# Reordering the last layers of an eight-core recommendation tower: A2 and O2 by column halves, T1 between them, T2 in two banks

## The chip, the cores and the metric

The kernel runs on all 8 cores of one Trainium2 chip, four on each die. Every core holds a copy of the same program and works on 64 of the 512 rows of the batch; the cores exchange nothing, but every core reads all the weights from the chip's memory. The metric is the device time in microseconds (us) of the slowest core. Before the change its median is 132.02 us over 3 runs (131.62 to 134.34).

## The reference

```python
e = stack([tbl_f[ids[:, f]] for f in range(8)], axis=1)          # 512 x 8 fields x 1024
t = tanh(relu(e[:, not_idx] @ Wn1 + bn1) @ Wn2 + bn2)            # two fields: N1, N2
iv = e with the fields not_idx replaced by t
and_out = relu(concat(pairs of iv) @ Wa1 + ba1) @ Wa2 + ba2      # two pairs: A1, A2
or_out  = relu(concat(pair  of iv) @ Wo1 + bo1) @ Wo2 + bo2      # one pair:  O1, O2
z = (sum of and_out + or_out + unpaired fields of iv) / count    # 512 x 1024
h = relu(concat(z, dense_ctx) @ W_top1 + b_top1)                 # 1024+16 -> 512: T1
y = relu(h @ W_top2 + b_top2) @ W_top3                           # 512 -> 256: T2, then 1
```

All tensors are fp32. N1, N2, A2 and O2 have 1024 x 1024 weights, A1 and O1 have 2048 x 1024.

## The kernel before

**Stream and units.** The weights come as one stream of 34.5 MiB, cut into "units" (list `UNITS`, L38 to L44): a layer, a first row tile of 128 rows, a number of row tiles, a first column and a number of columns. A full unit is 4 row tiles by 512 columns, 1 MiB; in SBUF each of the 128 partitions gets 8 KiB of it in one piece. The SyncE queue (SP) issues one DMA for each unit in the order of the list (L261) into a ring `w_raw` of 9 MiB. It waits on `unit_used` until the ring's place, and one of 16 semaphores, is free.

**Three passes over a unit.** The big layers are multiplied in the rounded fp32r format, with a correction. ScalarE rounds a unit into `w_hi` (`weights_hi`, L489), VectorE writes the remainder over the raw unit (`weights_lo`, L623), and TensorE multiplies with `w_hi` (`hi_pass`, L291), then with `w_lo` (`lo_pass`, L298). N1, N2 and A1 have a third pass for the remainder of the activations; O1, A2 and O2 have 64 rows of values and 64 rows of remainders stacked in the stationary operand instead. T1 and T2 are plain fp32 and are read from `w_raw` without rounding.

**The last layers.** A2 and O2 accumulate in the same sums: z is kept in three parts, columns 0 to 511 (`z_ps[0]`), 512 to 767 and 768 to 1023. When the last unit of a part is done, VectorE reads it out, scaled and with the unpaired fields added (`z_read_out`, L765); TensorE transposes it and adds the stacked halves (`z_transposes`, L445); ScalarE copies it to `z` (`z_copy`, L592). T1 (`t1_unit`, L436) needs z by row tiles: 0 to 3 come from part 0, tiles 4 and 5 from part 1, tiles 6 and 7 from part 2. The order of the stream and of all engines is written out by hand: all of A2 by rows, both column halves together; O2's first 512 columns; O2's columns 512 to 767; T1 tiles 0 to 3; O2's columns 768 to 1023; T1 tiles 4 to 7; T2. On TensorE, T1's tiles 4 and 5 run before the transposes of part 2, and tiles 6 and 7 after them. T2 (L471) writes its two column blocks into one bank of the sum memory; ScalarE reads both (L605) when all of T2 is done, and two small products give y (L476).

**The start.** VectorE computes the indices of the fields, loads eight of them into registers (L681 to L683), and then prepares the biases (`ex`, L687), which TensorE needs for the first products (L302).

Of the kernel before, what the change touches and what calls it, by code (L numbers as in the profile page):

```python
# [29 lines left out]
A2_PARTS = ((0, KH), (4, 2), (6, 2))  # L30
# [3 lines left out]
def by_rows(layer, parts):  # L34
# [3 lines left out]
UNITS = (by_rows("n1", HALVES) + by_rows("n2", HALVES) + by_rows("a1", QUARTERS) + by_rows("o1", QUARTERS)  # L38
         + by_rows("a2", A2_PARTS)
         + [("o2", k, 2, 0, BANK) for k in (0, 2, 4, 6)]  # L40
         + [("o2", 0, KH, BANK, BANK // 2), ("o2", KH, KH, BANK, BANK // 2)]
         + [("t1", 0, 2, 0, D1), ("t1", 2, 2, 0, D1)]
         + [("o2", k, n, BANK + BANK // 2, BANK // 2) for k, n in ((0, 4), (4, 2), (6, 2))]
         + [("t1", 4, 2, 0, D1), ("t1", 6, 1, 0, D1), ("t1", 7, 1, 0, D1), ("t2", 0, 2, 0, D2), ("t2", 2, 2, 0, D2)])  # L44
# [6 lines left out]
U_Z = (U_O2 + 3, U_O2 + 5, SPLIT[-1])  # L51
# [5 lines left out]
TOP_AT = 20  # L57

# [56 lines left out]
def program(nc, table, ints, consts, extras, top, stream, out):  # L115
    V = table.shape[0]

    with ExitStack() as ctx:  # L118
# [95 lines left out]
        h2_ps = [acc[1][:, BANK + f * R:BANK + f * R + R] for f in range(D2 // P)]  # L214
# [62 lines left out]
        def _(pe):  # L277
# [95 lines left out]
            for i in range(8):  # L373
                u, q, b = U_O1 + i, i // 2, i % 2
                pe.wait_ge(slot_hi, 9 + q % 2)
                pe.wait_ge(slot_lo, 9 + q % 2)
                xs = both_of(or1[:, q % 2], q // 2 * KH)
                hi_pass(u, bank(1, b), xs)
                lo_pass(u, bank(1, b), xs, q == 3).then_inc(unit_used, 1)
# [15 lines left out]
            for u in range(U_A2, U_O2):  # L395
                _, k0, tiles, c0, _ = UNITS[u]
                pe.wait_ge(and_hi, k0 // KH + 1)
                pe.wait_ge(and_lo, k0 // KH + 1)
                xs = both_of(and2, k0)
                if c0 == 0:  # L400
                    hi_pass(u, z_ps[0], xs)
                    lo_pass(u, z_ps[0], xs).then_inc(unit_used, 1)
                else:

                    if k0 == 0:
                        pe.wait_ge(o1_rows, 1)
                        pe.matmul(z_ps[2], sel[:, SEL_Z, :], ex[:, BANK + BANK // 2:H], start=True, stop=False)
                    pe.wait_ge(hi_set, split_no(u) + 1)
                    for i in range(2 * tiles):
                        at = HI_AT[u] + i * BANK // 2  # L410
                        pe.matmul(z_ps[1 + i % 2], xs(i // 2), w_hi[:, at:at + BANK // 2], start=False, stop=False)
                    pe.wait_ge(lo_set, split_no(u) + 1)
                    for i in range(2 * tiles):
                        at = RAW_AT[u] + i * BANK // 2
                        ins = pe.matmul(z_ps[1 + i % 2], xs(i // 2), w_lo[:, at:at + BANK // 2], start=False, stop=False)
                    ins.then_inc(unit_used, 1)
                if u in (U_A2 + 1, U_A2 + 2):
                    pe.wait_ge(and_lo, 2)
                    pe.wait_ge(o1_rows, u - U_A2)
                    summed_transposes(sums[0][u - U_A2 - 1], rows_b[:, (u - U_A2 - 1) * BANK:(u - U_A2) * BANK], or_tp)  # L420
# [9 lines left out]
            def t1_unit(u):  # L430
                _, k0, tiles, _, _ = UNITS[u]
                pe.wait_ge(raw_in[u % IN_FLIGHT], 16 * (u // IN_FLIGHT + 1))
                for k in range(k0, k0 + tiles):
                    for f in range(D1 // P):
                        at = (k - k0) * D1 + f * P
                        ins = pe.matmul(h1_ps[f], w_raw[:, RAW_AT[u] + at:RAW_AT[u] + at + P], z[:, k, :], start=False, stop=k == KT - 1 and f % 2 == 1)  # L436
                        if k == KT - 1 and f == 1:
                            ins.then_inc(h1_done, 1)
                return ins
# [7 lines left out]

            for u in range(U_O2, U_Z[1]):
                o2_unit(u)
            z_transposes(0)  # L450
            o2_unit(U_Z[1])
            pe.wait_ge(z_set, 1)
            t1_unit(U_T1).then_inc(unit_used, 1)
            t1_unit(U_T1 + 1).then_inc(unit_used, 1)
            z_transposes(1)
            for u in range(U_T1 + 2, U_Z[2] + 1):
                o2_unit(u)
# [4 lines left out]
            t1_unit(U_T2 - 2).then_inc(unit_used, 1)  # L462
            t1_unit(U_T2 - 1).then_inc(h1_done, 1)

            for u in (U_T2, U_T2 + 1):
                pe.wait_ge(raw_in[u % IN_FLIGHT], 16 * (u // IN_FLIGHT + 1))
                pe.wait_ge(h1_set, u - U_T2 + 1)
                for i in range(2):
                    for f in range(D2 // P):
                        at = RAW_AT[u] + i * D2 + f * P  # L470
                        ins = pe.matmul(h2_ps[f], w_raw[:, at:at + P], h1[:, 2 * (u - U_T2) + i, :],  # L471
                                        start=u == U_T2 and i == 0 and f == 0, stop=u == N_UNIT - 1 and i == 1 and f == D2 // P - 1)
            ins.then_inc(h2_done, 1)
# [6 lines left out]
        def _(act):  # L480
# [93 lines left out]
            for u in range(23, U_A2 + 2):  # L574
                weights_hi(u)
            for b in range(2):
                if b == 0:
                    act.wait_ge(rest_added, NG)
                read_out(rows_b, 1, b, ACT.Copy, U_O1 + 7 + b, o1_rows)
                weights_hi(U_A2 + 2 + b)  # L580
            weights_hi(U_A2 + 4)
            for h in range(2):
                act.wait_ge(or_tp, h + 1)
                act.activation(or2[:, halved(h), HI, :], sums[0][h], ACT.Relu).then_inc(or_hi, 1)
                weights_hi(U_A2 + 5 + h)
            for u in range(U_O2 + 1, U_T1):
                weights_hi(u)
# [5 lines left out]

            z_copy(0)
            for u in range(U_T1 + 2, U_Z[2] + 1):
                weights_hi(u)
            z_copy(1)
            z_copy(2)
            for h in range(2):
# [3 lines left out]
            act.wait_ge(h2_done, 1)  # L603
            for f in range(D2 // P):
                act.activation(h2[:, f, :], h2_ps[f], ACT.Relu, bias=con[:, C_B2 + f:C_B2 + f + 1]).then_inc(h2_set, 1)  # L605
# [6 lines left out]
        def _(dve):  # L612
# [19 lines left out]
            def add_rest(n):  # L632
# [3 lines left out]
                else:  # L636
# [201 lines left out]
```

## Time and profile before

| what | us |
|---|---|
| median of 3 runs | 132.02 |
| the profiled execution, its own time | 131.97 |
| its span on core 5, the slowest (first to last instruction) | 130.0 |
| spans of the eight cores | 128.1 to 130.0 |
| TensorE / VectorE / ScalarE busy on core 5 | 115.0 / 94.5 / 82.5 |

The profile is of one execution, with all eight cores; where no core is named, core 5 is meant. Times in rows are from the span's start. PE is TensorE, PEld its weight loads, DVE VectorE, ACT ScalarE, SP SyncE. Matmuls are pipelined and their ends are modelled, so a PE row's end lies somewhat after the start of the next. An idle time in brackets is the engine's wait just ahead of that row, with what ended it.

### The profile page before, as it was taken

The numbers are of one execution on the slowest core, as the hardware profiler recorded it, in microseconds if no ns is written. First come the engines' busy times: TensorE is split into PE (matmuls) and PEld (weight loads), VectorE is DVE, ScalarE is ACT, GpSimd is POOL, SyncE is SP. The second block draws the span as 40 slices with busy tenths as digits, with TensorE's granted clock in tenths as the row PEclk, the third lists the DMA queues.
The fourth block names the chain that finished last, engine by engine and source line by source line (L and its number), as shares of the span: only waits on it lengthen the run. The fifth ranks groups of instructions, "written<-read, shape, count | busy, mean of one in ns | idle before, by whom it ended". The sixth has DMA issues, their size and how long they took to land.

```text
span 130.0 us, 1633 instructions; the slowest of 8 cores (128.1 to 130.0 us)
## 1 busy us (share of the span) xinstructions
PE 115.0 (88%) x587; PEld 94.2 (72%) x587; DVE 94.5 (73%) x100; ACT 82.5 (63%) x86; POOL 4.3 (3%) x8
## 2 busy tenths in 40 slices
PE   0796369999999992999999999999989998999893
PEld 0794257788877870778888868867867984799891
DVE  0820975799798896789999879976779997917100
ACT  3073836964987679959967797765579686316012
POOL 0660000000000000000000000000000000000000
PEclk9999955599999999779999999999999999999998
DMA  6799999999999999999999999999999999994000
GB/s 75 177 294 302 319 330 348 330 340 358 343 345 345 353 330 338 343 353 343 345 338 345 338 352 343 328 310 323 342 336 339 331 342 332 306 340 178 30 0 0
DMA packets 7538, 38.56 MB, mean 297 GB/s; under 512 B 975, under 2 KB 1103, under 8 KB 4204
## 3 DMA queue, kind: packets, MB, share of 16 engines
q1 hardware_dynamic: 6786, 36.23, 83.3%
q0 software_dynamic: 576, 2.10, 5.3%
q10 hardware_dynamic: 170, 0.16, 0.4%
q8 instruction: 4, 0.07, 0.2%
q14 instruction: 2, 0.02, 0.0%
HBM read 38.48 MB, written 0.00 MB: 296 GB/s over the span
## 4 chain that ended last, share of the span: by engine, by line
PE 50%; DMA 39%; ACT 4%; issue 2%; DVE 1%; POOLq 1%; POOL 1%; ACTq 0%
DMA w_raw<-stream 29%; PE acc L291 22%; PE acc L298 14%; DMA e_rows<-table,e_idx 9%; PE tps L436 6%; ACT w_hi L489 2%; PE tps L306 2%; PE acc L302 2%; DMA ints_i<-ints 2%; PE acc L471 2%; PE tps L445 1%; PE tps L311 1%; POOL e_rows L273 1%; POOLq L118 1%; DVE w_lo L623 1%
## 5 line engine op out<-in xcount | busy, mean ns | idle before, releaser
L623 DVE TENSOR_TENSOR w_lo<-w_raw,w_hi 128x2048 fp32r<-128x2048 f32 (+2 forms) x39 | 73.7, 1906 | 13.4 <-ACT w_hi L489 13.0
L489 ACT CAST w_hi<-w_raw 128x2048 fp32r<-128x2048 f32 (+2 forms) x39 | 62.0, 1600 | 19.7 <-DMA w_raw<-stream 17.1
L298 PE MATMUL acc<-w_lo,or 128*128 128x512 f32 (+1 forms) x56 | 14.2, 367 | 0.7 <-DVE w_lo L623 0.7
L291 PE MATMUL acc<-w_hi,or 128*128 128x512 f32 (+1 forms) x56 | 14.6, 373 | 0.0
L298 PEld LDWEIGHTS acc<-w_lo,or 128*128 128x128 f32 x56 | 9.6, 188 | 3.4 <-DVE w_lo L623 1.9
L291 PE MATMUL acc<-w_hi,and_first 128*128 128x512 f32 x32 | 9.4, 430 | 2.6 <-ACT and_first L497 2.6
L291 PEld LDWEIGHTS acc<-w_hi,or 128*128 128x128 f32 x56 | 9.3, 189 | 2.1 <-issue 0.9
L316 PE MATMUL tps<-con 128*128 128x128 f32 x36 | 6.7, 375 | 4.0 <-DMA con<-consts 4.0
L306 PE MATMUL tps<-con,e_rows 128*128 128x128 f32 x32 | 6.1, 354 | 4.4 <-DMA e_rows<-table,e_idx 4.4
L291 PEld LDWEIGHTS acc<-w_hi,and_first 128*128 128x128 f32 x32 | 6.6, 211 | 4.5 <-ACT and_first L497 3.1
L316 PEld LDWEIGHTS tps<-con 128*128 128x128 f32 x36 | 6.5, 203 | 4.0 <-DMA con<-consts 4.0
L291 PE MATMUL acc<-w_hi,x 128*128 128x512 f32 x32 | 9.2, 429 | 0.0
L306 PEld LDWEIGHTS tps<-con,e_rows 128*128 128x128 f32 x32 | 4.8, 182 | 5.5 <-DMA e_rows<-table,e_idx 5.5
L291 PE MATMUL acc<-w_hi,hid 128*128 128x512 f32 x32 | 8.4, 398 | 0.0
L291 PE MATMUL acc<-w_hi,and_second 128*128 128x512 f32 x32 | 8.2, 389 | 0.0
L436 PE MATMUL tps<-z,w_raw 128*128 128x64 f32 x64 | 7.6, 274 | 0.4 <-ACT z L592 0.4
L291 PEld LDWEIGHTS acc<-w_hi,x 128*128 128x128 f32 x32 | 6.4, 206 | 2.0 <-issue 0.7
L436 PEld LDWEIGHTS tps<-z,w_raw 128*128 128x128 f32 x64 | 7.4, 192 | 0.5 <-ACT z L592 0.5
L516 ACT COPY entries<-tps 128x512 f32<-128x512 f32 x6 | 3.3, 590 | 5.8 <-PE tps L306 3.1
L291 PEld LDWEIGHTS acc<-w_hi,hid 128*128 128x128 f32 x32 | 5.8, 188 | 1.6 <-issue 0.4
L291 PEld LDWEIGHTS acc<-w_hi,and_second 128*128 128x128 f32 x32 | 6.0, 188 | 1.3
L687 DVE SCALAR_TENSOR_TENSOR ex<-ex_hi,extras_raw 12x1024 fp32r<-12x1024 f32 x1 | 1.3, 1273 | 5.3 <-issue 5.3
(106 smaller groups left out, 126.7 us busy)
## 6 DMA issues: line engine op xcount, KB each, us to landing
w_raw<-stream SPq DMA_DIRECT2D x26, 1024.0 KB, 16.4
w_raw<-stream SPq DMA_DIRECT2D x14, 512.0 KB, 17.8
w_raw<-stream SPq DMA_DIRECT2D x6, 256.0 KB, 16.0
con<-consts ACTq DMA_DIRECT2D x1, 102.5 KB, 3.2
e_rows<-table,e_idx POOLq DMA_INDIRECT x4, 9.4
extras_raw<-extras ACTq DMA_DIRECT2D x1, 48.5 KB
top_sb<-top SPq DMA_DIRECT2D x1, 38.2 KB
ints_i<-ints SPq DMA_DIRECT2D x1, 8.5 KB, 2.2
```

Of the source, the lines that this page charges most:

```text
L118: with ExitStack() as ctx:
L273: pool.indirect_dma_start(e_rows[g][:], None, table, bass.IndirectOffsetOnAxis(ap=e_idx[:, g:g + 1], axis=0), bounds_check=V - 1, oob_is_e ...
L291: ins = pe.matmul(dst, x_of(i), w_hi[:, HI_AT[u] + i * n:HI_AT[u] + (i + 1) * n], start=False, stop=stop and i == tiles - 1)
L298: ins = pe.matmul(dst, x_of(i), w_lo[:, RAW_AT[u] + i * n:RAW_AT[u] + (i + 1) * n], start=False, stop=stop and i == tiles - 1)
L302: pe.matmul(dst, sel[:, kind, :], ex[:, b * BANK:b * BANK + n], start=start, stop=False)
L306: ins = pe.transpose(tp[:, k, :], rows[:, k * P:(k + 1) * P], ident)
L316: pe.transpose(tps[1][:, KT - 1, :], ident, ident)
L436: ins = pe.matmul(h1_ps[f], w_raw[:, RAW_AT[u] + at:RAW_AT[u] + at + P], z[:, k, :], start=False, stop=k == KT - 1 and f % 2 == 1)
L471: ins = pe.matmul(h2_ps[f], w_raw[:, at:at + P], h1[:, 2 * (u - U_T2) + i, :], start=u == U_T2 and i == 0 and f == 0, stop=u == N_UNIT - 1 ...
L489: act.copy(w_hi[:, HI_AT[u]:HI_AT[u] + n], w_raw[:, RAW_AT[u]:RAW_AT[u] + n]).then_inc(hi_set, 1)
L516: act.copy(entries[:, halved(h), 2 * g:2 * g + 2, :].rearrange("p k j b -> p k (j b)"), tps[g % 2][:, halved(h), :]).then_inc(emb_set[h], 1)
L623: dve.tensor_tensor(w_lo[:, RAW_AT[u]:RAW_AT[u] + n], w_raw[:, RAW_AT[u]:RAW_AT[u] + n], w_hi[:, HI_AT[u]:HI_AT[u] + n].bitcast(F32), ALU. ...
```

## The change

The order of the stream and of the engines is rewritten from the last quarter of O1 on; no arithmetic is added or dropped.

- O1's last 2 MiB and all of A2 come in units of 512 KiB (2 row tiles by 512 columns). The stream has 50 units in place of 46, the same bytes.
- Order: A2's first 512 columns, O2's first 512 columns, then A2's columns 512 to 1023 in four units, with T1's tiles 0 and 1 behind the first of them and tiles 2 and 3 behind the second; then O2's columns 512 to 767, 768 to 1023, T1 tiles 4 to 7, T2. From O2's last 256 columns on, the stream is as before.
- Part 0 of z is read out behind O2's first columns, transposed behind A2's first unit of the second half, and T1's tiles 0 to 3 run between A2's units.
- VectorE reads part 1 out after it has done the remainder of O2's first unit of the last 256 columns, where before it did so ahead of it; TensorE's transposes of part 1 follow that unit too.
- T1's tiles 4 and 5 are split: the transposes of part 2 come between them.
- T2's two column blocks lie in two banks, and the first block is finished first: ScalarE may read it while TensorE does the last three products of the second.
- VectorE's register loads at the start are spread: two stand behind `ex`, the other six behind later work.

```diff
-UNITS = (... + by_rows("o1", QUARTERS) + by_rows("a2", A2_PARTS) + [o2 first 512] + [o2 512:768] + [t1 0..3] + [o2 768:1024] + ...)
+UNITS = (... + by_rows("o1", QUARTERS[:3])
+         + [("o1", 12, 2, 0, BANK), ("o1", 12, 2, BANK, BANK), ("o1", 14, 2, 0, BANK), ("o1", 14, 2, BANK, BANK),
+            ("a2", 0, 2, 0, BANK), ("a2", 2, 2, 0, BANK), ("a2", 4, 2, 0, BANK), ("a2", 6, 2, 0, BANK),
+            ("o2", 0, 2, 0, BANK), ("o2", 2, 2, 0, BANK), ("o2", 4, 2, 0, BANK), ("o2", 6, 2, 0, BANK),
+            ("a2", 0, 2, BANK, BANK), ("t1", 0, 2, 0, D1), ("a2", 2, 2, BANK, BANK), ("t1", 2, 2, 0, D1),
+            ("a2", 4, 2, BANK, BANK), ("a2", 6, 2, BANK, BANK), ("o2", 0, 4, BANK, BANK // 2), ("o2", 4, 4, BANK, BANK // 2),
...
-        h2_ps = [acc[1][:, BANK + f * R:BANK + f * R + R] for f in range(D2 // P)]
+        h2_ps = [acc[1 - f][:, BANK:BANK + R] for f in range(D2 // P)]
...
             # TensorE, from A2's second half on
+            a2_unit(unit("a2", 0, BANK))
+            z_transposes(0)
+            a2_unit(unit("a2", 2, BANK))
             pe.wait_ge(z_set, 1)
-            t1_unit(U_T1).then_inc(unit_used, 1)
-            t1_unit(U_T1 + 1).then_inc(unit_used, 1)
+            t1_tile(unit("t1", 0, 0), 0)
+            t1_tile(unit("t1", 0, 0), 1).then_inc(unit_used, 1)
+            a2_unit(unit("a2", 4, BANK))
+            t1_tile(unit("t1", 2, 0), 2)
+            t1_tile(unit("t1", 2, 0), 3).then_inc(unit_used, 1)
+            a2_unit(unit("a2", 6, BANK))
+            o2_unit(unit("o2", 0, BANK))
+            o2_unit(unit("o2", 4, BANK))
+            o2_unit(unit("o2", 0, BANK + BANK // 2))
             z_transposes(1)
...
             pe.wait_ge(z_set, 2)
-            t1_unit(U_Z[2] + 1).then_inc(unit_used, 1)
+            t1_tile(unit("t1", 4, 0), 4)
             z_transposes(2)
+            t1_tile(unit("t1", 4, 0), 5)
             pe.wait_ge(z_set, 3)
...
+            t2_product(0, 0)
+            t2_product(1, 0)
+            t2_product(0, 1)
+            pe.wait_ge(raw_in[(U_T2 + 1) % IN_FLIGHT], 16 * ((U_T2 + 1) // IN_FLIGHT + 1))
+            pe.wait_ge(h1_set, 2)
+            t2_product(2, 0)
+            t2_product(3, 0).then_inc(h2_done, 1)
+            t2_product(1, 1)
+            t2_product(2, 1)
+            t2_product(3, 1).then_inc(h2_done, 1)
...
             # VectorE
+            weights_lo(unit("o2", 4, BANK))
+            weights_lo(unit("o2", 0, BANK + BANK // 2))
             z_read_out(1)
-            for u in range(U_T1 + 2, U_Z[2] + 1):
-                weights_lo(u)
+            weights_lo(unit("o2", 4, BANK + BANK // 2))
+            weights_lo(unit("o2", 6, BANK + BANK // 2))
             z_read_out(2)
```

## Rows read from the trace of the kernel before

**Rows 1.** The page's second part, 40 equal slices of the span: DMA share and rate.
```profile
DMA  6799999999999999999999999999999999994000
GB/s 75 177 294 302 319 330 348 330 340 358 343 345 345 353 330 338 343 353 343 345 338 345 338 352 343 328 310 323 342 336 339 331 342 332 306 340 178 30 0 0
```

**Rows 2.** Spans of two cores; the other six lie between 128.1 and 129.4.
```profile
core 2: 129.8 us, clock 0.945
core 5: 130.0 us, clock 0.943
```

**Rows 3.** Who waited for whom: total us, times, longest us.
```profile
ACT w_hi L489 <- DMA w_raw<-stream: 17.1, 17, 2.7
```

**Rows 4.** Groups by line with shapes apart: busy us, mean ns, idle before.
```profile
L623 DVE TENSOR_TENSOR w_lo<-w_raw,w_hi 128x2048 fp32r<-128x2048 f32 x26 | 59.4, 2290 | 9.7 <-ACT w_hi L489 9.5
L623 DVE TENSOR_TENSOR w_lo<-w_raw,w_hi 128x1024 fp32r<-128x1024 f32 x11 | 13.2, 1221 | 3.7 <-ACT w_hi L489 3.6
```

**Rows 5.** Core 5, stretches: busy PE, PEld, DVE, ACT, POOL; clock; DMA share; GB/s.
```profile
55.00:83.00 28.00, 28.00 (x124) 22.75 (x123) 25.93 (x18) 21.87 (x20) 0.00 (x0) 0.96 1.00 343
93.00:109.00 16.00, 15.49 (x88) 12.66 (x87) 13.79 (x12) 12.80 (x14) 0.00 (x0) 1.00 1.00 336
```

**Rows 6.** Core 2, the same two stretches.
```profile
55.00:83.00 28.00, 28.00 (x131) 22.92 (x131) 26.90 (x19) 21.49 (x20) 0.00 (x0) 1.00 1.00 343
93.00:109.00 16.00, 14.61 (x83) 11.54 (x83) 13.70 (x12) 12.19 (x14) 0.00 (x0) 1.00 1.00 327
```

**Rows 7.** Core 5, the end in order of time: start, us, engine, line, operation.
```profile
114.52 3.68 PE L436 MATMUL tps<-z,w_raw 128*128 128x64 f32 x32
116.77 2.09 ACT L489 CAST w_hi<-w_raw 128x1024 fp32r<-128x1024 f32 x3 [2.68 <-DMA w_raw<-stream]
117.85 2.43 DVE L623 TENSOR_TENSOR w_lo<-w_raw,w_hi 128x1024 fp32r<-128x1024 f32 x3 [2.65 <-ACT w_hi L489]
119.13 0.54 PEld L298 LDWEIGHTS acc<-w_lo,or 128*128 128x128 f32 x4 [0.16 <-DVE w_lo L623]
120.67 1.89 PE L436 MATMUL tps<-z,w_raw 128*128 128x64 f32 x16
120.87 0.48 DVE L765 SCALAR_TENSOR_TENSOR rows_a<-acc,inv_count,e_rows 128x256 f32<-128x256 f32 x1 [0.60 <-PE acc L298]
122.40 0.61 PE L445 MATMUL tps<-con,rows_a 128*128 128x64 f32 x4
123.05 0.27 ACT L592 COPY z<-tps 128x128 f32<-128x128 f32 x1 [4.03 <-PE tps L445]
123.37 2.00 PE L436 MATMUL tps<-z,w_raw 128*128 128x64 f32 x16 [0.35 <-ACT z L592]
125.38 1.97 PE L471 MATMUL acc<-h,w_raw 128*128 128x64 f32 x16
127.38 0.52 ACT L605 ACTIVATE h<-acc,con 128x64 f32<-128x64 f32 x2 [1.70 <-PE acc L471]
```

**Rows 8.** Core 2, the same end: T1's block, remainders, transposes, O2's last pass.
```profile
114.58 3.68 PE L436 MATMUL tps<-z,w_raw 128*128 128x64 f32 x32
116.89 2.43 DVE L623 TENSOR_TENSOR w_lo<-w_raw,w_hi 128x1024 fp32r<-128x1024 f32 x3 [1.63 <-ACT w_hi L489]
118.10 0.61 PE L445 MATMUL tps<-con,rows_a 128*128 128x64 f32 x4
120.27 0.40 PE L298 MATMUL acc<-w_lo,or 128*128 128x256 f32 x2
```

**Rows 9.** Core 5, the start: the biases on VectorE and their first use.
```profile
12.68 1.27 DVE L687 SCALAR_TENSOR_TENSOR ex<-ex_hi,extras_raw 12x1024 fp32r<-12x1024 f32 x1 [5.31 <-issue]
21.15 2.07 PE L302 MATMUL acc<-ex,sel 12*128 12x512 f32 x4
```

**Rows 10.** The page's sixth part, DMA issues: count, KB each, median us to landing.
```profile
w_raw<-stream SPq DMA_DIRECT2D x26, 1024.0 KB, 16.4
w_raw<-stream SPq DMA_DIRECT2D x14, 512.0 KB, 17.8
```

More of the change, by code:

```diff
@@ L29 @@
 HALVES = ((0, KH), (KH, KH))
-A2_PARTS = ((0, KH), (4, 2), (6, 2))
 QUARTERS = ((0, KH), (KT, KH), (KH, KH), (KT + KH, KH))
@@ L57, with unit @@
 TOP_AT = 20
+def unit(layer, row, column):
+    return [v[0:2] + v[3:4] for v in UNITS].index((layer, row, column))
+U_Z = (unit("o2", 6, 0), unit("o2", 4, BANK), unit("o2", 6, BANK + BANK // 2))
 def split_no(u):
@@ L372, in _ @@
                 bias(bank(1, b), BANK, b, SEL_O1)
[L373 to L377, printed above, removed]
+            for u in range(U_O1, U_A2):
+                _, row, tiles, c0, _ = UNITS[u]
+                i, j, b = u - U_O1, row // KT, c0 // BANK
+                pe.wait_ge(slot_hi, 9 + j)
+                pe.wait_ge(slot_lo, 9 + j)
+                xs = both_of(or1[:, j], row % KT)
                 hi_pass(u, bank(1, b), xs)
-                lo_pass(u, bank(1, b), xs, q == 3).then_inc(unit_used, 1)
+                lo_pass(u, bank(1, b), xs, row + tiles == 2 * KT).then_inc(unit_used, 1)
                 if i in (1, 2):
@@ L402, in _, with or_transposes @@
                     lo_pass(u, z_ps[0], xs).then_inc(unit_used, 1)
[L403 to L420, printed above, removed]
+                    return
+                if k0 == 0:
+                    pe.wait_ge(o1_rows, 1)
+                    pe.matmul(z_ps[2], sel[:, SEL_Z, :], ex[:, BANK + BANK // 2:H], start=True, stop=False)
+                pe.wait_ge(hi_set, split_no(u) + 1)
+                for i in range(2 * tiles):
+                    at = HI_AT[u] + i * BANK // 2
+                    pe.matmul(z_ps[1 + i % 2], xs(i // 2), w_hi[:, at:at + BANK // 2], start=False, stop=False)
+                pe.wait_ge(lo_set, split_no(u) + 1)
+                for i in range(2 * tiles):
+                    at = RAW_AT[u] + i * BANK // 2
+                    ins = pe.matmul(z_ps[1 + i % 2], xs(i // 2), w_lo[:, at:at + BANK // 2], start=False, stop=False)
+                ins.then_inc(unit_used, 1)
+            def or_transposes(h):
+                pe.wait_ge(and_lo, 2)
+                pe.wait_ge(o1_rows, h + 1)
+                summed_transposes(sums[0][h], rows_b[:, h * BANK:(h + 1) * BANK], or_tp)
             def o2_unit(u):
@@ L428, in o2_unit, with t1_tile @@
                 lo_pass(u, z_ps[part], both_of(or2, k0), u in U_Z).then_inc(unit_used, 1)
-            def t1_unit(u):
-                _, k0, tiles, _, _ = UNITS[u]
+            def t1_tile(u, k):
                 pe.wait_ge(raw_in[u % IN_FLIGHT], 16 * (u // IN_FLIGHT + 1))
[L433 to L438, printed above, removed]
+                for f in range(D1 // P):
+                    at = RAW_AT[u] + (k - UNITS[u][1]) * D1 + f * P
+                    ins = pe.matmul(h1_ps[f], w_raw[:, at:at + P], z[:, k, :], start=False, stop=k == KT - 1 and f % 2 == 1)
+                    if k == KT - 1 and f == 1:
+                        ins.then_inc(h1_done, 1)
                 return ins
@@ L446, in z_transposes @@
                 ins.then_inc(z_tp, 1)
-            for u in range(U_O2, U_Z[1]):
-                o2_unit(u)
+            a2_unit(unit("a2", 0, 0))
+            or_transposes(0)
+            a2_unit(unit("a2", 2, 0))
+            or_transposes(1)
+            a2_unit(unit("a2", 4, 0))
+            a2_unit(unit("a2", 6, 0))
+            o2_unit(unit("o2", 0, 0))
+            o2_unit(unit("o2", 2, 0))
+            o2_unit(unit("o2", 4, 0))
+            o2_unit(unit("o2", 6, 0))
+            a2_unit(unit("a2", 0, BANK))
@@ L461, in _ @@
             pe.wait_ge(z_set, 3)
[L462 to L472, printed above, removed]
@@ L750, in _, with or_rest @@
                 weights_lo(21 + h)
-            for u in range(23, U_A2 + 5):
-                weights_lo(u)
-            for h in range(2):
+            def or_rest(h):
                 dve.wait_ge(or_hi, h + 1)
```

99 lines of the change are left out of this document (63 added, 36 removed).

## The prediction

> **What bounds the kernel now.** The page comes first. Its slices show the DMA engines busy at nine tenths or more from the third slice until about 117 us, at 294 to 358 GB/s, and then a fall to 178 and 30 GB/s [rows 1]. Until then the weights' stream sets the pace, which the waits confirm: ScalarE, the first engine to touch a unit, waits for the stream 17 times, 17.1 us in all [rows 3]. So everything ahead of the stream's end has slack. A half unit of 512 KiB takes 0.524 MB / 0.336 MB per ns = 1.56 us to arrive at the rate of the last stretch [rows 5], and VectorE, the slowest of the three engines on it, needs 1.22 us [rows 4].
>
> What counts is the end, read in order of time on the slowest core, 5. TensorE looks like the bound there: T1's tiles 0 to 3 (114.52, 3.68 us), O2's last units, T1's tiles 4 and 5 (120.67), transposes (122.40), tiles 6 and 7 (123.37), T2 (125.38), the two ScalarE reads (127.38) follow one another with hardly a gap [rows 7]. But look at the other engines in the same rows. ScalarE stood idle for 2.68 us until O2's first unit of the last 256 columns had landed, at 116.77. VectorE's three remainders began at 117.85 and ran without a pause to 120.28, and TensorE's weight load at 119.13 waited 0.16 us for the first of them. From there to T1 at 120.67 TensorE made six passes over 256 KiB each, 1.54 us or 0.26 each, so the last began at about 120.41, 0.13 us after its remainder was ready. On core 5, then, the stream and VectorE bring O2's last unit just before TensorE is free for it: T1's block of 3.68 us lies in the stream's shadow, not on the path. On core 2, the next slowest [rows 2], it is otherwise: its remainders began at 116.89 and were over at 119.32, TensorE came out of T1's block only at 118.10 and ended O2 at about 120.5 [rows 8]. There the block is worth something.
>
> **The change part by part**, for core 5 of the profiled execution: 131.97 us, 1.97 of it outside the span of 130.0. The median of the runs, 132.02, is 0.05 from it, so I count from 131.97.
>
> *T1's tiles 0 to 3 and part 0's transposes move out of the end.* They go between A2's units, under the stream: each pair of tiles takes 3.68 / 2 = 1.84 us of TensorE, and the half unit of A2 beside it four passes over 256 KiB, 1.03 us: 2.87 us in a stretch in which the two bring 1 MiB, 3.1 us. It fits, with little to spare, and two half units of A2 and two of O2 without T1 follow, 4.1 us of work in 6.2 us of stream, in which TensorE can catch up. If that cover failed, TensorE would enter O2's last units late, by up to the 1.84 us of a pair. What comes late next is nothing: the stream from O2's last 256 columns on is unchanged, byte for byte, so its first unit lands at 116.77 as before. Gain on core 5: at most the 0.13 us above; I take 0, the bounds are 0 and -0.13. On core 2 it is the distance from VectorE's end to TensorE's end, below.
>
> *Part 1's read-out moves behind a remainder.* Before, VectorE did it while it waited. Now it stands between the three remainders, which are back to back: 2.43 + 0.48 = 2.91 us (0.48 is part 2's read-out of the same shape), so that the last remainder is ready at 117.85 + 2.91 = 120.76 instead of 120.28 [rows 7]. Queued behind it are O2's last two remainders, for which TensorE's last passes wait. TensorE then needs some 0.3 us for the last pass (0.26) and its hand-over (121.06) against T1's start at 120.67: **+0.39**. The bounds are 0, if TensorE were late for another reason, and +0.48.
>
> *T1's tiles 4 and 5 split.* Before: 16 rows (two to a product) in 122.40 - 120.67 = 1.73 us, transposes of 0.61 us, then a wait to 123.37 for ScalarE's copy, that is 0.36 us [rows 7]. Now tile 5, 0.87 us, runs while the copy (0.27 us) is made, and the read-out (0.48 us) runs beside tile 4 (0.87 us). The wait goes: **-0.36**. If the copy came late by more than 0.5 us it would be back; nothing else is queued on ScalarE there.
>
> *T2 in two banks.* The two reads took 0.52 us after T2's end [rows 7]. The first now runs beside the last three products, 6 of 16 rows of 1.97 us, or 0.74 us: **-0.26**. The wait for the second half of h1 now stands after three products in place of four, 0.74 us into T2; that half is ready one ScalarE instruction after T1, an estimated 0.3 us into T2 by the copy of that shape (0.27 us). Bounds 0 and -0.30.
>
> *Smaller units, O1's last 2 MiB and A2's first 2 MiB.* Four more transfers, and 4 MiB in 4 KiB pieces for each partition, where it was 8 KiB. The two remainders of 1.22 us cost 0.15 us more than one of 2.29 [rows 4], four times over, in stretches where ScalarE and VectorE wait for the stream; hidden. For the stream itself there is a row: where the units are of 1 MiB core 5 moved 343 GB/s, where they are of 512 KiB 336, its DMA engines fully busy in both [rows 5]. 4.19 MB at 336 takes 12.48 us, at 343 12.22: **+0.26** for all landings after. Core 2 falls from 343 to 327 [rows 6]: 12.81, **+0.60**, the upper bound; the lower is 0, if the lower rate belongs to the stretch and not to the size. I take 0.26, the slowest core's own.
>
> The Trainium skill speaks against this part: DMA: Bandwidth & Descriptors (Rules for kernel authors) wants at least 1 MiB in each transfer, and its section on one transfer's anatomy puts a fixed cost of about 2 us on each, measured on another queue. Here the measured loss is that of the rates above, since the transfers queue behind each other. By the page's fixed cost, were none of it hidden, four more transfers would add an estimated 8 us, and the sum would be about 140.
>
> *Register loads spread.* `ex` was made at 12.68, after an idle time of 5.31 us in which VectorE loaded registers; TensorE first used it at 21.15 [rows 9], 7.2 us after it was done. It will be done about 4 us earlier, and nobody waits for it. The later loads fall to VectorE while the stream is the bound. 0. If the cover were gone, 5.3 us of loads would be late by as much, but they are in slack of that size.
>
> **Sum for core 5:** 0.39 - 0.36 - 0.26 + 0.26 = +0.03, so 132.0. **For core 2:** O2's last pass at 116.89 + 2.91 + 0.30 = 120.10 against 120.5 is -0.4; -0.36 and -0.26; with +0.60 for its stream, -0.42. So core 5 stays the slowest. In other executions the last core's stream will be as late as core 5's or a little less; I take **131.9 us**, no change that can be told.
>
> **The rivals.**
>
> *A: the end was TensorE's, and the slowest core behaves like core 2.* For it: TensorE hardly pauses there on core 5 too [rows 7], and the margin of VectorE is 0.13 us. Without the price on the stream that is -0.4 - 0.36 - 0.26 = -1.02: **131.0**. Against it: core 5 set the time, and 0.48 us of VectorE's work was added to it. Chance 0.28.
>
> *B: the whole block counts.* A reader of TensorE's row alone would take off 3.68 us, the wait and the read: 131.97 - 3.68 - 0.36 - 0.26 = **127.7**. It needs O2's last unit about 3 us earlier, which the idle 2.68 us of ScalarE ahead of 116.77 excludes unless the stream itself came sooner, and its bytes and its last part are the same. Chance 0.04.
>
> *C, slower: the small transfers delay the stream by more than it gains.* Without the stream's price the sum is -0.23, so this decides from a price of 0.23 us on. At core 2's price of 0.60 the time is 132.3; the far row is the time from issue to landing, 17.8 us for 512 KiB against 16.4 for 1 MiB [rows 10], and with 1.4 us later landings it is **133.1**. For it: the rates. Against it: the longer landing is mostly queueing, as the queue is as deep in bytes. Chance 0.15, of which 0.01 lies above 134.6.
>
> *D: the transfers' fixed cost shows.* Four more transfers, each paid with a gap, at the 2.68 us for which ScalarE waited longest near the end [rows 7]: 10.7 us, **142.7**. The rate in the stretch of 512 KiB, with the DMA engines' share at 1.00, speaks against any such gap [rows 5]. It is what the fixed cost of the page named above would do. Chance 0.03.
>
> **How the numbers follow.** The forecast (stream and VectorE set the end of the latest core, gains and losses cancel) has 0.50 and its own range is 131.4 to 132.4: the sum with the stream's price at 0 and at 0.60, with 0.2 for the read-out's bounds. With A at 0.28, reaching to 130.8, and C to 132.8, all but about 0.1 lies in **130.8 to 132.8**. A measurement of this kernel can tell about 2% (2.6 us) from no change. Faster by that is B: 0.04. Slower is D and C's far end: 0.04. Within it is the rest: 0.92.
>
> **What would show it.** Right: on the latest core ScalarE still waits for the stream ahead of O2's last 256 columns, TensorE's waits for VectorE grow there (0.16 us before) with a read-out of 0.48 us between the remainders; no wait of 0.36 us between transposes and T1's tiles 6 and 7; one ScalarE read, not two, between T2 and y; about 336 GB/s already from O1's end on. Wrong: TensorE back to back from A2's second half to the end, with VectorE idle, is A or worse (the cover of T1's tiles failed); a rate below 330 GB/s on the slowest core from O1's end on is C; O2's last cast much before 116 us is B.

## The result and the profile after

Over 21 executions of each kernel on several chips, the changed kernel took 131.33 us in the median (130.14 to 137.12) against 132.64 (131.62 to 139.36): a ratio of 0.9909, 95% interval [0.9882, 0.9936]. That is 1.2 us or 0.9% faster, surely more than nothing and less than the 2% that one measurement can tell. In some executions one die is disturbed, at a lower clock; they are in the medians but in no ratio, and where too few others are left (the run with fewer T1 products and the last four) no ratio is given, and only the tails of undisturbed cores are read.

The profiled execution of the changed kernel took 130.47 us. First its page: slices of DMA share and rate, the slowest cores' spans, and ScalarE's waits for the stream.

```profile
DMA  5799999999999999999999999999999999999100
GB/s 66 181 302 319 320 319 336 359 326 316 349 380 347 342 324 362 308 375 339 342 347 344 314 361 359 352 322 319 312 302 324 348 329 334 329 324 312 55 0 0
core 5: 128.4 us, clock 0.960
core 7: 128.6 us, clock 0.981
ACT w_hi L519 <- DMA w_raw<-stream: 21.4, 26, 2.5
```

As in [rows 1] the stream sets the pace to its end, and ScalarE still waits for it, now 26 times instead of 17 [rows 3], with four more units in the stream. The stretches that were read for the stream's price [rows 5, 6], now on cores 5 and 7 (columns as in [rows 5]):

```profile
93.00:109.00 16.00, 14.49 (x75) 10.44 (x75) 12.09 (x12) 10.64 (x14) 0.00 (x0) 1.00 1.01 334
...
93.00:109.00 16.00, 14.86 (x78) 11.02 (x78) 11.81 (x12) 10.93 (x14) 0.00 (x0) 1.00 1.01 328
```

The end of core 7, the slowest, in order of time (the rows that answer to [rows 7]):

```profile
115.65 2.09 ACT L519 CAST w_hi<-w_raw 128x1024 fp32r<-128x1024 f32 x3 [1.10 <-DMA w_raw<-stream]
116.74 1.23 DVE L665 TENSOR_TENSOR w_lo<-w_raw,w_hi 128x1024 fp32r<-128x1024 f32 x1 [0.92 <-ACT w_hi L519]
117.88 0.48 DVE L804 SCALAR_TENSOR_TENSOR rows_a<-acc,inv_count,e_rows 128x256 f32<-128x256 f32 x1
118.02 0.53 PEld L304 LDWEIGHTS acc<-w_lo,or 128*128 128x128 f32 x4 [0.66 <-DVE w_lo L665]
118.28 1.28 DVE L665 TENSOR_TENSOR w_lo<-w_raw,w_hi 128x512 fp32r<-128x512 f32 x2
119.99 1.00 PE L441 MATMUL tps<-z,w_raw 128*128 128x64 f32 x8
120.19 0.48 DVE L804 SCALAR_TENSOR_TENSOR rows_a<-acc,inv_count,e_rows 128x256 f32<-128x256 f32 x1 [0.64 <-PE acc L304]
120.83 0.61 PE L450 MATMUL tps<-con,rows_a 128*128 128x64 f32 x4
121.28 2.84 PE L441 MATMUL tps<-z,w_raw 128*128 128x64 f32 x24
121.48 0.27 ACT L611 COPY z<-tps 128x128 f32<-128x128 f32 x1 [2.03 <-PE tps L450]
124.13 1.97 PE L490 MATMUL acc<-h,w_raw 128*128 128x64 f32 x16
125.47 0.32 ACT L647 ACTIVATE h<-acc,con 128x64 f32<-128x64 f32 x1 [1.03 <-PE acc L490]
126.14 0.32 ACT L647 ACTIVATE h<-acc,con 128x64 f32<-128x64 f32 x1 [0.35 <-PE acc L490]
126.82 0.20 ACT L649 COPY y_row<-acc 1x64 f32<-1x64 f32 x1 [0.36 <-PE acc L506]
```

And the copy of y that ended before's tail on core 5, which [rows 7] leave out:

```profile
128.26 0.20 ACT L607 COPY y_row<-acc 1x64 f32<-1x64 f32 x1 [0.36 <-PE acc L476]
```

All signs that were named for the forecast are there but one. ScalarE still waits for the stream ahead of O2's last 256 columns (115.65). VectorE's read-out of 0.48 us stands between the remainders (117.88). TensorE's wait for a remainder has grown from 0.16 to 0.66 us (118.02). No wait stands between the transposes (120.83) and T1's tiles 5 to 7, which run as one block of 24 rows (121.28). One ScalarE read of T2 comes before T2's end and one after it.

The sign that is missing is the rate. From O1's end on it was to be about 336 GB/s, and below 330 on the slowest core it was to mean rival C. From 81 to 97 us the eight cores moved 322 GB/s in the mean and the slowest core, 7, moved 319; from 93 to 109 us core 7 moved 328. But the kernel before was no faster there, 325 in the mean from 81 to 97 us, and core 2 at 327 from 93 to 109 [rows 6]. So this sign could not tell C from the forecast.

**The tail, core by core.** Call the tail of a core the time from the start of VectorE's remainder of O2's first unit of the last 256 columns to the start of ScalarE's copy of y (117.85 to 128.26 on core 5 before, 116.74 to 126.82 here). Its parts, from the timelines of all eight cores:

| part of the tail, us | before | after |
|---|---|---|
| start of first remainder to end of last | 2.43 on all | 2.82 on all |
| from there to part 2's read-out | 0.60 (cores 4, 5), 0.85, 0.92, 1.33 to 1.64 (cores 0 to 3); mean 1.09 | 0.64 |
| first row of T1's tile 4 to T2 | 4.71 | 4.14 |
| T2 to the copy of y | 2.89 | 2.68 |
| whole tail | 10.42 to 11.46, mean 10.91 | 10.08 on seven cores, 10.17 on one |

The parts overlap a little, so they don't add up to the whole; their differences do. In the mean of the cores the tail lost 0.82 us: T1's tiles 4 and 5 split -0.57, T2 in two banks -0.21, and the new order 2.82 + 0.64 - 2.43 - 1.09 = -0.06.

### The profile page after: what moved, and what is told of

It is laid out like the page before. It is cut to its first block, busy times and chain, and to the rows that moved or that the text cites. A ratio compares the mean times of both kernels' runs of the same rounds, so it can differ in the third digit from the quotient of the medians.

```text
span 128.6 us, 1654 instructions; the slowest of 8 cores (126.9 to 128.6 us)
## 1 busy us (share of the span) xinstructions
PE 111.4 (87%) x587; PEld 90.1 (70%) x587; DVE 94.6 (74%) x104; ACT 83.4 (65%) x90; POOL 4.3 (3%) x8
## 4 chain that ended last, share of the span: by engine, by line
DMA 45%; PE 44%; ACT 5%; DVE 3%; issue 1%; ACTq 0%; POOLq 0%
DMA w_raw<-stream 38%; PE acc L297 20%; PE acc L304 14%; DMA e_rows<-table,e_idx 6%; ACT w_hi L519 4%; DVE w_lo L665 3%; PE tps L441 3%; PE tps L317 2%; DMA ints_i<-ints 2%; PE acc L490 2%; PE tps L399 1%; PE tps L312 1%; PE tps L450 1%; PE acc L308 1%; PE acc L392 0%
## 5 line engine op out<-in xcount | busy, mean ns | idle before, releaser
L519 ACT CAST w_hi<-w_raw 128x2048 fp32r<-128x2048 f32 (+2 forms) x43 | 62.9, 1472 | 23.1 <-DMA w_raw<-stream 21.4
L322 PE MATMUL tps<-con 128*128 128x128 f32 x36 | 6.1, 350 | 3.7 <-DMA con<-consts 3.7
L322 PEld LDWEIGHTS tps<-con 128*128 128x128 f32 x36 | 5.8, 188 | 3.7 <-DMA con<-consts 3.7
L297 PE MATMUL acc<-w_hi,x 128*128 128x512 f32 x32 | 8.3, 397 | 0.0
L312 PE MATMUL tps<-con,e_rows 128*128 128x128 f32 x32 | 4.4, 280 | 3.6 <-DMA e_rows<-table,e_idx 3.6
L297 PEld LDWEIGHTS acc<-w_hi,x 128*128 128x128 f32 x32 | 5.8, 188 | 1.6 <-ACT x L527 0.4
L312 PEld LDWEIGHTS tps<-con,e_rows 128*128 128x128 f32 x32 | 3.4, 140 | 4.6 <-DMA e_rows<-table,e_idx 4.6
L304 PE MATMUL acc<-w_lo,x 128*128 128x512 f32 x16 | 4.5, 405 | 1.7 <-DVE w_lo L665 1.7
L681 DVE SCALAR_TENSOR_TENSOR e_rows<-e_rows,w_rest,e_rows 128x1024 f32<-128x1024 f32 x3 | 3.8, 1279 | 2.5 <-ACT e_rows L551 2.5
```

The lines of the kernel that those rows point to most:

```text
L297: ins = pe.matmul(dst, x_of(i), w_hi[:, HI_AT[u] + i * n:HI_AT[u] + (i + 1) * n], start=False, stop=stop and i == tiles - 1)
L304: ins = pe.matmul(dst, x_of(i), w_lo[:, RAW_AT[u] + i * n:RAW_AT[u] + (i + 1) * n], start=False, stop=stop and i == tiles - 1)
L312: ins = pe.transpose(tp[:, k, :], rows[:, k * P:(k + 1) * P], ident)
L322: pe.transpose(tps[1][:, KT - 1, :], ident, ident)
L519: act.copy(w_hi[:, HI_AT[u]:HI_AT[u] + n], w_raw[:, RAW_AT[u]:RAW_AT[u] + n]).then_inc(hi_set, 1)
L681: dve.scalar_tensor_tensor(out=rest[:], in0=rows[:], scalar=w[:, 0:1], in1=rest[:], op0=ALU.mult, op1=ALU.add).then_inc(rest_added, 1)
```

## The experiments

Names: those that begin with `a_` are the changed kernel with an edit, those with `b_` the kernel before with one. The first four ran on one chip, the next three on another, the last four on a third.

**a_same: the changed kernel again.**

> The changed kernel once more, beside the variants of this call. All theories: about 1.2 us below the kernel before (ratio 0.991). The yardstick in the profile is the tail of each core: from the start of VectorE's remainder of O2's first unit of the last 256 columns to the start of ScalarE's copy of y. Before it was 10.4 us on cores 4 and 5 and 10.7 to 11.5 on the other six; here about 10.1 on all.

Measured: 132.45 us, ratio 0.9867 [0.982, 0.9914]; the tail is 10.08 us on all eight cores. It repeats the result and gives the scale for the next three.

**b_tail: only the two edits at the very end.**

```diff
 # the kernel before, with
-            t1_unit(U_Z[2] + 1).then_inc(unit_used, 1)
+            t1_tile(U_Z[2] + 1, 4)
             z_transposes(2)
+            t1_tile(U_Z[2] + 1, 5).then_inc(unit_used, 1)
...
-        h2_ps = [acc[1][:, BANK + f * R:BANK + f * R + R] for f in range(D2 // P)]
+        h2_ps = [acc[1 - f][:, BANK:BANK + R] for f in range(D2 // P)]
...  (and T2's products in the changed kernel's order, with a ScalarE wait for each column block)
```

> The kernel before with only the two changes at the very end: T1's tiles 4 and 5 split around the transposes, T2 in two banks. Tail theory: the prediction's terms 0.36 + 0.26 = 0.6 us faster on every core, late or not, 0.5 to 0.8 measured. Stream theory (the gain comes from smaller units and the new order): under 0.3.

Measured: 133.94 us, ratio 0.9864 [0.9801, 0.9928], or 1.8 us less, more than either theory said. The tails are 9.64 us on core 3, 9.65 on core 4 and up to 10.71, in the mean 10.07. The end of core 4 from its remainders on, where TensorE is not late from T1's block:

```profile
117.44 2.43 DVE L639 TENSOR_TENSOR w_lo<-w_raw,w_hi 128x1024 fp32r<-128x1024 f32 x3 [2.67 <-ACT w_hi L505]
...
120.27 1.00 PE L445 MATMUL tps<-z,w_raw 128*128 128x64 f32 x8
120.47 0.48 DVE L781 SCALAR_TENSOR_TENSOR rows_a<-acc,inv_count,e_rows 128x256 f32<-128x256 f32 x1 [0.60 <-PE acc L298]
121.10 0.61 PE L452 MATMUL tps<-con,rows_a 128*128 128x64 f32 x4
121.55 1.06 PE L445 MATMUL tps<-z,w_raw 128*128 128x64 f32 x8
...
124.41 1.97 PE L476 MATMUL acc<-h,w_raw 128*128 128x64 f32 x16
...
127.09 0.20 ACT L623 COPY y_row<-acc 1x64 f32<-1x64 f32 x1 [0.36 <-PE acc L492]
```

T1's tile 4 to T2 takes 124.41 - 120.27 = 4.14 us and T2 to the copy of y 2.68, as in the changed kernel. These two edits alone give the ratio of the whole change (a_same), within intervals of about 0.6% to either side; and on a core such as this one the old order is the better one by 10.08 - 9.65 = 0.43 us, the read-out that doesn't stand between the remainders.

**a_no_tail: all but those two edits** (the changed kernel with the reverse of the diff above).

> The changed kernel without those two: tiles 4 and 5 ahead of the transposes, T2 in one bank and read when all is done; new units, order and loads stay. Tail theory: 0.6 us slower than the changed kernel, so 0.5 to 0.7 us faster than the kernel before, which is what T1's block is worth there less the read-out of part 1 between the remainders. The prediction's step (block worth 0, read-out 0.39, stream 0.26): 0.6 us slower than the kernel before. Stream theory: 1 us faster than the kernel before.

Measured: ratio 0.9996 [0.994, 1.0053]. Tails of 10.85 us on seven cores; 4.71 and 2.89 are back. So the rewritten stream, T1's tiles between A2's units and the moved read-out together are worth nothing that can be measured (the interval reaches about 0.7 us to either side); against the mean tail of before, 10.91, they are worth 0.06. None of the three expectations came true: the block's worth and the read-out between the remainders cancel. Core 1 is an exception, 12.17 us. Its stretches (columns as in [rows 5]) and its row of T2:

```profile
120.00:122.00 2.00, 1.65 (x16) 1.51 (x14) 0.00 (x0) 0.27 (x1) 0.00 (x0) 1.00 0.04 14
122.00:124.00 2.00, 1.99 (x19) 1.88 (x17) 0.00 (x0) 0.56 (x2) 0.00 (x0) 1.00 0.00 0
124.00:126.00 2.00, 2.00 (x12) 2.00 (x11) 0.00 (x0) 0.00 (x0) 0.00 (x0) 0.50 0.00 0
```

```profile
123.48 3.18 PE L493 MATMUL acc<-h,w_raw 128*128 128x64 f32 x16
```

TensorE's granted clock fell from 1.00 to 0.50 about 0.5 us into T2, which took 3.18 us instead of 1.97.

**b_less_t1: T1's block in the end without its work.** The kernel before, with 7 of the 8 products left out in each of the first two T1 units, two tiles each; 14 of 16 in all (28 of the 32 rows of a trace, two to a product), so its y is not the reference's. The transfers stay.

```diff
-                for k in range(k0, k0 + tiles):
-                    for f in range(D1 // P):
+                few = u in (U_T1, U_T1 + 1)
+                for k in range(k0, k0 + (1 if few else tiles)):
+                    for f in range(1 if few else D1 // P):
```

> The kernel before with T1's tiles 0 to 3 cut to 2 of their 16 products (14 are left out, so y is not that of the reference): TensorE's block of 3.7 us shrinks to 0.5, the stream and all orders stay. The prediction's step (the block lies in the stream's shadow on the latest core): 0 to 0.13 us faster. Rival A (the end was TensorE's on the core that counts): 0.5 to 0.9 us faster, tails of 9.9 to 10.4 us on all cores. Reading of TensorE's row alone: 3 us faster.

Measured: no ratio; the one undisturbed execution took 132.57 us, where the kernel before took 131.97 to 133.69 on that chip. On cores 0, 3 and 5 the tail is 10.42 or 10.43 us, that of the late cores of before. Core 0:

```profile
118.12 2.43 DVE L624 TENSOR_TENSOR w_lo<-w_raw,w_hi 128x1024 fp32r<-128x1024 f32 x3 [1.85 <-ACT w_hi L490]
...
121.15 0.48 DVE L766 SCALAR_TENSOR_TENSOR rows_a<-acc,inv_count,e_rows 128x256 f32<-128x256 f32 x1 [0.60 <-PE acc L298]
...
128.54 0.20 ACT L608 COPY y_row<-acc 1x64 f32<-1x64 f32 x1 [0.36 <-PE acc L477]
```

So without the block TensorE is not late on these cores, and nothing more is gained, which bounds the block's whole worth at before's excess of 0 to 1.04 us (mean 0.49). On cores 1, 2 and 4 it is 12.01, 11.95 and 11.42, for a reason that neither theory had. Core 2's stretches:

```profile
114.00:117.00 3.00, 1.54 (x10) 1.22 (x9) 1.75 (x3) 2.25 (x4) 0.00 (x0) 0.93 0.98 336
117.00:119.00 2.00, 2.00 (x11) 2.00 (x11) 0.68 (x2) 0.00 (x0) 0.00 (x0) 0.50 0.45 171
119.00:121.00 2.00, 2.00 (x16) 2.00 (x15) 0.48 (x1) 0.00 (x0) 0.00 (x0) 0.75 0.03 11
```

TensorE, busy 1.54 of 3 us from 114 to 117 where it was busy 3.00 on this core before, was then granted half its clock (1.2 of 2.4 GHz) for O2's last passes. So work that is not on the path may be what keeps the clock up. That isn't the whole of it: on cores 0, 3 and 5 the same work was gone (core 3 was busy 1.32 us of the same three), and their clock stayed at 1.00.

**a_full_units: the stream's units as before where nothing forces them small.** The changed kernel with O1's last 2 MiB and A2's first columns in units of 1 MiB, 46 units in all (the expectation's 44 is a slip).

```diff
-UNITS = (... + by_rows("o1", QUARTERS[:3]) + [("o1", 12, 2, 0, BANK), ... ("a2", 6, 2, 0, BANK),
+UNITS = (... + by_rows("o1", QUARTERS) + [("a2", 0, 4, 0, BANK), ("a2", 4, 4, 0, BANK),
```

> The changed kernel with O1's last 2 MiB and A2's first 512 columns in units of 1 MiB again (44 units in place of 50... the bytes are the same). The prediction's term: the stream gains 0.26 us, so 0.26 us faster than the changed kernel. Stream theory (smaller units are what brought the gain): 0.5 to 1 us slower. Third view, from the rates after the change (335 GB/s on average of the eight cores between 93 and 109 us, 332 before): no difference, within 0.2 us.

**a_loads: VectorE's register loads back ahead of `ex`.**

```diff
+            field = [dve.value_load(...) for j in range(2)]
+            slot = [dve.value_load(...) for s in range(NPAIR)]
             dve.wait_ge(extras_hi, 1)
             dve.scalar_tensor_tensor(out=ex[:], ...)
-            field = [...]  (and the later loads)
```

> The changed kernel with VectorE's eight register loads back ahead of the biases. The prediction: 0, nobody waits for the biases until 21 us and the stream is the bound. Start theory (the earlier biases bring the stream's consumers forward): 0.3 us or more slower. The place to see it: the biases at 12.7 in place of about 9 us, TensorE's first use unchanged near 21 us, and the first cast of O2's last 256 columns no later than in the changed kernel.

Measured, on one chip: a_full_units 133.34 us, ratio 0.9856 [0.9797, 0.9915]; a_loads 133.73, ratio 0.9898 [0.9825, 0.9971]. Both tails are 10.08 us on every core, and both intervals hold the changed kernel's own ratio. The loads: `ex` on core 7, first of the changed kernel, then of a_loads.

```profile
8.39 1.27 DVE L725 SCALAR_TENSOR_TENSOR ex<-ex_hi,extras_raw 12x1024 fp32r<-12x1024 f32 x1 [0.92 <-ACT sel L534]
```

```profile
12.59 1.27 DVE L728 SCALAR_TENSOR_TENSOR ex<-ex_hi,extras_raw 12x1024 fp32r<-12x1024 f32 x1 [5.34 <-issue]
```

The 4.2 us are real and in slack: in a_loads `ex` is done at 13.86, and TensorE first uses it on that core at 19.06. The units: from 81 to 109 us, in the mean of eight cores, a_full_units moved 335.7 GB/s, the two kernels with small units on the same chip 331.8 (a_loads) and 334.9 (the next one). That would be a price of 0.2% to 1.2% on a stretch of 28 us, 0.07 to 0.33 us; but in the two main profiles the changed kernel moved 329.1 in it and the kernel before 328.7. Over the whole stretch it can't be told from nothing. Split at 97 us, more shows. From 81 to 97 us the two kernels with the old units moved 325.2 (before) and 328.3 GB/s (b_tail), three with the new stream 322.2 (after), 321.2 (a_same) and 323.5 (a_no_tail): 0.5% to 2.2% less, 0.1 to 0.35 us, about the prediction's term. From 97 to 109 us it is 333.1 and 330.1 against 338.3, 337.1 and 336.3: the loss is made up. On a_full_units's chip the first part has the same sign, 337.8 against 334.7 and 336.3, but the second makes nothing up, 333.0 against 328.1 and 333.1. What makes the second part of the new stream faster elsewhere no run shows. The Trainium skill's DMA: Bandwidth & Descriptors (Rules for kernel authors) asks for at least 1 MiB in each transfer. By it a_full_units should have gained; beyond the 0.4% to 0.9% of that first part no run here shows it.

**a_early_part1: part 1's read-out ahead of the remainder again.** The changed kernel, in which T1's tile 3 moves behind O2's columns 512 to 767, so that TensorE has work while VectorE reads part 1 out.

```diff
-            t1_tile(unit("t1", 2, 0), 2)
-            t1_tile(unit("t1", 2, 0), 3).then_inc(unit_used, 1)
+            t1_tile(unit("t1", 2, 0), 2).then_inc(unit_used, 1)
             a2_unit(unit("a2", 6, BANK))
...
-            o2_unit(unit("o2", 0, BANK + BANK // 2))
+            t1_tile(unit("t1", 2, 0), 3)
             z_transposes(1)
+            o2_unit(unit("o2", 0, BANK + BANK // 2))
...
-            weights_lo(unit("o2", 0, BANK + BANK // 2))
             z_read_out(1)
+            weights_lo(unit("o2", 0, BANK + BANK // 2))
```

> The changed kernel with part 1 taken out of the remainders: T1's tile 3 moves behind O2's columns 512 to 767, VectorE reads part 1 out ahead of the remainder of O2's next unit (as before the change), and TensorE transposes it ahead of that unit. Tail theory: the 0.39 us that the read-out cost between the remainders comes back on every core, so the tail from the first of the three remainders to the copy of y falls from 10.08 to about 9.7 us on all cores, which neither kernel has; time 0.4 us below the changed kernel, some 1.2 to 1.6 below the kernel before. Rival: TensorE is late with O2's columns 512 to 767, VectorE waits for it with the remainder behind, and the tail stays at 10.1 or grows.

Measured: 135.31 us, ratio 0.9961 [0.9914, 1.0009]: no gain over the changed kernel. The tail is 9.64 us on seven cores, as the read-out's term says, but it begins later. Core 0:

```profile
116.41 1.57 ACT L519 CAST w_hi<-w_raw 128x1024 fp32r<-128x1024 f32 x2 [0.49 <-DMA w_raw<-stream]
117.24 0.74 PE L304 MATMUL acc<-w_lo,or 128*128 128x256 f32 x4 [0.30 <-DVE w_lo L665]
...
118.01 0.48 DVE L804 SCALAR_TENSOR_TENSOR rows_a<-acc,inv_count,e_rows 128x256 f32<-128x256 f32 x1 [0.83 <-PE acc L304]
...
118.41 2.42 DVE L665 TENSOR_TENSOR w_lo<-w_raw,w_hi 128x1024 fp32r<-128x1024 f32 x3
```

The remainders start 2.00 us after the cast (1.08 in the changed kernel): VectorE waits 0.83 us for TensorE to end part 1, then reads it out, and O2's next unit waits behind both. On core 4 the clock fell to 0.50 here too, at about 120.2 us, behind TensorE's waits for the last units, and its tail took 12.60 us.

**a_act_read: part 1 read out by ScalarE**, between its last two casts, with the unpaired fields added by two small products ahead of time.

```diff
+            act.wait_ge(unit_used, U_Z[1] + 1)
+            act.activation(rows_a[:, 4 * P:6 * P], z_ps[1], ACT.Copy, scale=inv_count[:, 0:1]).then_inc(z_rows, 1)
             weights_hi(unit("o2", 6, BANK + BANK // 2))
...
-            z_read_out(1)
```

> The changed kernel with part 1's read-out moved from VectorE to ScalarE, between its last two casts (ScalarE only scales; the unpaired fields' share is added by two products into the transposes' sums, ahead of time, behind T1's tile 3). VectorE's three remainders are back to back again. Tail theory: 10.08 us from the first remainder to the copy of y falls by the read-out's 0.39 to 9.7 on all cores, and the first remainder still follows its cast by 1.08 us; time 0.4 us below the changed kernel, 1.2 to 1.6 below the kernel before. Rival: ScalarE's last cast comes late and the remainder waits for it, the tail stays at 10.1.

Measured, on the die that was not disturbed: tails of 10.39, 10.22, 10.08 and 10.34 us, no better than 10.08, as the rival said. Core 5:

```profile
118.31 0.61 ACT L522 CAST w_hi<-w_raw 128x512 fp32r<-128x512 f32 x1
...
118.95 0.69 DVE L670 TENSOR_TENSOR w_lo<-w_raw,w_hi 128x512 fp32r<-128x512 f32 x1 [0.42 <-ACT w_hi L522]
```

The read-out of 0.48 us now delays the last cast, and VectorE's last remainder waits 0.42 us for that. It only changes engines.

**a_same_2, b_tail_2, a_no_tail_2: the first three again, on the third chip.**

> The changed kernel on this chip, for the comparison within this call. Tails of 10.08 us on all cores; 0.8 to 1.2 us below the kernel before.

> The kernel before with the split tiles and T2 in two banks alone, again, to see whether the new order and units add anything. Tail theory: tails of 9.64 us where the stream is late and up to 10.7 where it is early, 10.07 in the mean, so the same time as the changed kernel within 0.3 us. Order theory: 0.5 us or more slower than the changed kernel.

> The changed kernel without those two, again. Tail theory: tails of 10.85 us on all cores, 0.77 us slower than the changed kernel, and within 0.4 us of the kernel before. Order theory: 0.5 us or more faster than the kernel before.

Measured, tails of undisturbed cores only: the changed kernel 10.08 us (10.44 and 10.16 on two cores where the last unit landed late); b_tail 9.64 to 11.05, mean 10.32; a_no_tail 10.85 or 10.86, and on cores 0, 3 and 6 about 12 (11.97, 11.93, 12.33), again with T2 at a fallen clock (T2 to the copy of y 4.00, 3.96 and 4.37 us). They repeat the parts. Against 10.08, the new order is worth 0.24 us in this execution of b_tail and nothing in the first (10.07). Of whole times they say little: three undisturbed executions of b_tail took 130.96 to 131.38 us, one of a_no_tail 132.27 and one of the kernel before 132.11.

## Why the prediction was right, and where its terms were off

It said no change that can be told, 131.9 us, for the reason that what sets the end of the latest core is the stream and then VectorE, while gains and losses of some tenths cancel. The first half is shown; the cancelling went less far than it said, by two terms. That 131.33 lies so near to 131.9 is in part luck: the forecast counted from 131.97, and over 21 executions the kernel before took 132.64. Taken off 131.97, the measured 1.2 us gives 130.8, the low end of the range. In size the gain is rival A's (-1.02), but not by A's terms: its -0.4 for the block and the read-out is -0.06 in the mean of the cores.

- **T1's block out of the end: 0 on the late core. Right.** On cores 4 and 5 of before, where the last units landed latest, the time from VectorE's last remainder to the read-out is 0.60 us, which is what it is in b_tail's best cores too, and b_less_t1 without the block has that same tail of 10.42 on its cores with an unchanged clock. Rival B's 3.68 us is not there. What hides the block is the stream.
- **Part 1's read-out: +0.39. Right within 0.05:** b_tail's 9.64 against 10.08 is +0.44 on a late core. Two errors of the step nearly cancel: it lengthened the remainders by 0.48, measured are 0.39 (2.82 against 2.43), and it put the last pass and hand-over at 0.3, where 120.67 - 120.28 = 0.39 were taken before [rows 7] and 119.99 - 119.56 = 0.43 after.
- **T1's tiles 4 and 5 split: -0.36. Mis-sized, -0.57.** The step counted only the idle time in brackets ahead of tiles 6 and 7. But the transposes ahead of it ran out with nothing behind them: from their start to the next T1 row went 123.37 - 122.40 = 0.97 us before [rows 7] and 121.28 - 120.83 = 0.45 now. So the gap cost 0.52, of which 0.36 is the wait and 0.16 the run-out of the last transposes, which the next products now cover; the other 0.05 is in T1's own 32 rows (3.69 us in place of 3.74), and no run says why.
- **T2 in two banks: -0.26. Nearly right, -0.21.** T2 to y: 2.89 to 2.68. What is left behind T2's end (126.10) is one read, 0.04 + 0.32 us, where it was two, 0.03 + 0.52 [rows 7].
- **The stream's price: +0.26, up to +0.60. Mis-sized; about 0.** The eight cores' mean from 93 to 109 us was 331.9 GB/s before and 334.9 after, with 343.4 and 342.9 from 55 to 83. Units of 512 KiB fill that stretch in both kernels, so the lower rate there is no price of the change; core 2's 327 was the lowest but one of eight cores, from 326 to 338. Where the units did become smaller, a loss of up to the forecast's size shows from 81 to 97 us and is made up by 109 (see a_full_units). The sum is the lower of the two bounds that the step gave.
- **Register loads: 0. Right** (a_loads). Rival D, a fixed cost for each transfer, shows in no run; rival C needed a late stream and gains no larger than forecast, and had neither: ScalarE's first cast of O2's last 256 columns begins at 115.37 us in the mean of the eight cores before and at 114.77 after.
- **Core 5 as the core that counts.** The step that took the slowest core of one execution for the slowest of all is the doubtful one. On the other six cores the block's excess was 0.25 to 1.04 us, as rival A has it of core 2. Which core is last changes from one execution to the next; so the mean over the cores is the better sum (argued, not shown), and there the new order is -0.49 + 0.39 + 0.04 = -0.06. The forecast's loss on late cores and rival A's gain on early ones are both there, and they cancel. On a late core alone the terms as measured give 0.44 - 0.57 - 0.21 = -0.34, which is what the profiles show (10.42 to 10.08).

With the terms as measured: -0.57 - 0.21 - 0.06 = -0.84 us of the tail, in the mean of the cores. The two edits at the end are the whole of it, as far as the intervals tell, shown from both sides: alone they give 0.9864 (b_tail), without them the rest gives 0.9996 (a_no_tail). The spans of the eight cores bear it out on that chip: 129.34 us in the mean before (10 executions), 128.29 with the whole change (4), 128.33 with the two edits alone (3), 129.29 without them (4): -1.05, -1.01 and -0.05.

What stays open is the rest. The slowest core's time fell by 1.2 us, where the tail explains 0.8 in the mean of the cores and 0.34 on a late one. In the two main profiles the rest is the stream: the first cast of O2's last 256 columns began at 116.77 us on core 5 before and at 115.65 on core 7 after. But that isn't repeated: in the mean of the cores this cast began at 115.47 in a_same and 115.25 in a_no_tail, as it did in the kernel before (115.37) and in b_tail (115.35). The main interval reaches down to 0.85 us (0.64% of 132.64), so the rest may be chance of when the last units land. Against that, the intervals of a_same and b_tail, 1.1 to 2.4 and 1.0 to 2.7 us, lie above 0.84 on their chip. So the split may do more than its 0.57 in some executions, by the clock: without it T2 ran at a fallen clock on 4 of the 30 undisturbed cores that were profiled, with it on none of 58 (the last section; a_early_part1 aside). But all 4 are among the 16 cores of a_no_tail and its repeat; of the 8 of the kernel before and the 6 of b_less_t1 there is none. No run tells the two apart. Nor did any kernel beat both: a tail of 9.64 on every core would need part 1 read out earlier with neither VectorE nor ScalarE late for it, and neither of the two ways tried was that.

## What to carry to other kernels

Ask of a block of work not how long it is but what lands behind it: 3.68 us of TensorE in the stream's shadow were worth nothing on the latest core, while 0.78 us came from two small edits behind the last byte, where each wait counts in full. Measure a gap from start to start, since the idle column leaves out the run-out of the work ahead of it. And make the sum for every core, not for the slowest of one execution.

## What was not expected

TensorE's clock can fall within the last 10 us of this kernel when its work is thinned out there. Three kernels' profiles show it: b_less_t1 (cores 1, 2, 4; on core 2 TensorE was busy 1.54 of 3 us, then 0.50 granted), a_early_part1 (core 4), and a_no_tail with its repeat (cores 1 and 0, 3, 6, within T2). It costs 1.0 to 3.0 us of such a core's tail. Core 4 of a_early_part1 had TensorE busy 1.23 of the 2 us before. Thin work alone doesn't decide it: cores 0, 3 and 5 of b_less_t1 kept 1.00, core 0 with TensorE busy 0.71 of the 2 us from 117 to 119. Ahead of T2 the pause is shorter, the one between the transposes and tiles 6 and 7 (busy 1.65 of 2 us on a_no_tail's core 1), and the kernel before has it too, without a fall in its profile (2.63 or 2.65 of 3 us from 121 to 124 on every core); the split has closed it (2.99 or 3.00 there in the changed kernel). That this pause makes the fall is argued, not shown. The Trainium skill's TensorE: Matmul & The Clock Gate (Part 1: The HAM clock gate) says that half rate is the default state and activity releases it. The granted 0.50 after TensorE's waits agrees with it; why other cores kept 1.00 after waits as long no run here shows.
